# 32-query attention blocks, value matmuls in 32x32 tiles and an edge copy by DMA in a six-layer stage on eight cores

## The chip, the cores and the metric

The kernel runs on the eight cores of one Trainium2 chip, each on two of the sixteen sequences, with no traffic between cores. The metric is the device time of the slowest core in microseconds (us). Engines are named as in the profile: PE (TensorE), DVE (VectorE), ACT (ScalarE), POOL (GpSimd), SP (SyncE, which here only issues DMAs).

## The reference

Input is 16 x 256 x 128 in fp32. Four parts follow one another, each on a layer-normed input and added to the stream: a latent attention with 16 heads, six layers of local attention and feed-forward, a state space layer, and two more layers of local attention with a window of 64. The change is in the second part. Cut to what matters of it:

```python
DEPTH, HEADS, DIM_HEAD, WINDOW = 6, 16, 64, 32        # n = 256 tokens, dim 128
def local_attention(q, k, v):
    nw = n // w                                       # blocks of w = 32 queries
    bq, bk, bv = (t.reshape(b, h, nw, w, d) for t in (q, k, v))
    def look(t):                                      # keys of the block and of the one before it
        p = jnp.pad(t, ((0, 0), (0, 0), (1, 0), (0, 0), (0, 0)))
        return jnp.concatenate([p[:, :, :nw], p[:, :, 1:]], axis=3)
    bk2, bv2 = look(bk), look(bv)                     # 64 key slots for each query block
    mask = (it < jb) | (it > jb + w) | (jb == -1)
    sim = jnp.einsum('bhwie,bhwje->bhwij', bq, bk2) * 8.0
    attn = jax.nn.softmax(jnp.where(mask, -big, sim), -1)
    return jnp.einsum('bhwij,bhwje->bhwie', attn, bv2)
for i in range(DEPTH):
    x = attn_layer(shift_tokens(x), Wqkv[i], q_scale[i], k_scale[i], Wo[i]) + x   # l2norm, rotary, local attention, Wo
    x = ffn_layer(shift_tokens(x), ln_g[i], ln_b[i], W1[i], b1[i], W2[i], b2[i]) + x
```

## The kernel before

Everything is fp32 except the mask. A core's work in the six-layer stage (`Stage` "lb") is cut into 12 blocks: six layers times two sequences of 256 tokens. A block has two tiles of 128 tokens. Each engine runs its own list of steps, in an order written out by hand in the table `ORDER`, one list for PE, ACT, DVE and POOL; engines meet only in semaphores. A word such as `S1.2''` is step S of tile 1, part 2, and each mark ' stands for one block back: in round n of the loop it belongs to block n - 2. So two to three blocks are under way at once. A step waits for its inputs and for its output buffer, and everything behind it in its engine's list waits too.

PE's steps of a tile are: Q (`project`, six 128x512 projections, four for queries and keys, two for values), R (`turn_qk`, four groups of transposes of the rotated queries and keys), S (`scores`, four groups of four heads), P (`turn_p`, four groups of transposes of the probabilities), V (`values`, four groups), O (`turn_o`), W (`wo_tile`). For a whole block follow N and B (turns around the layer norm), F (`ff_in`), D (`ff_out`). A score group first writes the mask into a PSUM bank with a bf16 matmul of 512 columns and then adds, for each head, pieces of 64 queries by up to 96 keys: 64x64, 64x96 and in odd tiles 64x32 for keys of the tile before. Each head thus has 128 key slots. All heads of a group lie in the same half of the partitions (`head_of`), so they use the same half of the array's rows.

DVE takes the maximum over 128 slots and subtracts it (`less_max`, L885 and L888), ACT takes the exponential (`exp`, L648), PE turns the probabilities 128x128 (L1214), ACT copies them out of PSUM (`pT_store`), and PE multiplies them with V: two matmuls a head with all 128 key slots in the rows, one for each 64 queries. V of a tile is in `v_tile`; the first 64 queries of an odd tile need keys across the tile border and take them from `v_edge`, which ACT fills beside `v_tile` in `v_store`. DVE normalises (`normalise`, L899 and L904) with the sum that a column of ones in V yields.

Queries and keys take a longer way: ACT squares (L624), DVE sums and rotates (L868, L874, L875), POOL adds (a, L512), makes the inverse root of the norms (i, L519 and L492 to L499) and multiplies (m, L525), PE turns them (L1185). The feed-forward passes DVE (x, l, k, e, y), POOL (s) and ACT (n, g). The first projection of a block's next layer needs the stream that step y of the same sequence stores and step h shifts.

SP issues all weight loads of a layer in a row, each behind the wait for its buffer:

```python
                for L in range(c.LAYERS):
                    if L >= 1:
                        sp.wait_ge(c.tables, L)
                    load_rows(L)
                    if L >= 2:
                        sp.wait_ge(c.proj_full, (L - 1) * T * c.J)
                    load_qkv(L)
```

## Time and profile before

Median of three runs 942.61 us, from 939.05 to 944.49. The profiled execution is known by its span, from the first to the last instruction: 943.7 us on the slowest core, core 1; the eight cores lie between 934.2 and 943.7.

| | PE | DVE | ACT | POOL |
|---|---|---|---|---|
| busy, us | 804.1 | 563.0 | 495.4 | 414.3 |
| share of the span | 85% | 60% | 52% | 44% |
| instructions | 7162 | 1159 | 890 | 762 |

The six-layer stage runs from about 108 to 737 us, the two-layer stage with window 64 is the end of the kernel. A busy PE is not PE at its peak: matmuls overlap, and the times at which one step follows the next say more than the durations. An idle time is written behind a row in brackets, with the instruction that ended it. PEclk is the share of the full clock of 2.4 GHz that TensorE was granted; it takes the values 1.0 and 0.5 (1.2 GHz), and means lie between.

### The profile page before, as it was taken

The page shows a single profiled execution, that of the slowest core. Times are in us where ns is not written, and L with a number is a line of the kernel's source. Part 1 is how long each engine was busy: PE and PEld are TensorE (multiplying, and loading weights), DVE is VectorE, ACT ScalarE, POOL GpSimd, SP SyncE. Part 2 cuts the span into 40 slices and gives each one's busy share as a digit, 9 for nine tenths or more (in the row PEclk, how much of TensorE's full clock was granted, in tenths as well). Part 3 has the DMA queues.
Part 4 walks back from the last instruction along what each step waited for, and adds up shares of the span by engine and source line. Part 5 has one row for each costly group of instructions (what it writes and reads, how often), then busy time and mean ns, then how long its engine had stood idle before and what let it go on. Part 6 is the DMA issues. An engine that isn't in the chain of part 4 may idle for free.

```text
span 943.7 us, 18985 instructions; the slowest of 8 cores (934.2 to 943.7 us)
## 1 busy us (share of the span) xinstructions
PE 804.1 (85%) x7162; PEld 562.2 (60%) x7162; DVE 563.0 (60%) x1159; ACT 495.4 (52%) x890; POOL 414.3 (44%) x762
## 2 busy tenths in 40 slices
PE   3999669899999989898989898989887784698985
PEld 1888436566665757575757575756665472366663
DVE  2433356585766767666767575858564464476662
ACT  1555235565646565565656565656563441356652
POOL 2000174372828182737464554637270241655550
PEclk9999678999999999999999999999999795799997
DMA  6000120010101010011001000000000300100000
GB/s 166 27 1 1 34 90 2 1 68 24 29 2 68 16 37 2 7 63 44 9 1 68 23 25 1 1 1 3 1 2 1 89 1 24 50 1 2 1 2 11
DMA packets 18842, 23.61 MB, mean 25 GB/s; under 512 B 2968, under 2 KB 16320, under 8 KB 17984
## 3 DMA queue, kind: packets, MB, share of 16 engines
q1 hardware_dynamic: 18752, 22.40, 8.0%
q8 instruction: 58, 0.95, 0.4%
q14 instruction: 32, 0.26, 0.1%
HBM read 22.13 MB, written 0.26 MB: 24 GB/s over the span
## 4 chain that ended last, share of the span: by engine, by line
PE 66%; DVE 12%; POOL 10%; ACT 6%; issue 5%; DMA 1%; SPq 1%; POOLq 0%; DVEq 0%; ACTq 0%
PE sc L1054 16%; PE proj L1054 13%; PE ops L1054 10%; PE acc L1054 8%; PE turn L1214 5%; PE turn L1185 5%; PE turn L1054 3%; PE turn L1238 2%; POOL rcs L525 2%; DVE ssq L868 1%; ACT probT L563 1%; DVE rcs L874 1%; DVE rcs L875 1%; PE turn L1105 1%; PE acc L1058 1%
## 5 line engine op out<-in xcount | busy, mean ns | idle before, releaser
L512 POOL TENSOR_TENSOR rcs<-rcs 128x512 f32<-128x512 f32 x112 | 141.7, 1270 | 217.3 <-DVE rcs L875 215.7
L1054 PE MATMUL proj<-wqkv,hT 128*128 128x512 f32 x336 | 186.7, 648 | 14.0 <-DVE rcs L875 7.9
L1054 PEld LDWEIGHTS sc<-kT,region 64*64 64x64 f32 x2240 | 98.2, 136 | 34.5 <-issue 34.5
L1054 PE MATMUL sc<-kT,region 64*64 64x64 f32 (+3 forms) x2240 | 115.9, 239 | 0.0
L525 POOL TENSOR_TENSOR rcs<-rcs,inv 128x512 f32<-128x512 f32 x112 | 114.1, 1043 | 1.6
L563 ACT ACTIVATE probT<-turn 128x512 f32<-128x512 f32 x144 | 84.4, 595 | 37.2 <-PE turn L1214 35.8
L624 ACT ACTIVATE region<-proj 128x512 f32<-128x512 f32 x112 | 66.6, 594 | 61.7 <-PE proj L1054 61.6
L648 ACT ACTIVATE prob<-prob 128x512 f32<-128x512 f32 x112 | 70.3, 629 | 52.6 <-DVE prob L888 52.1
L868 DVE TENSOR_REDUCE ssq<-region 128x8 f32<-128x512 f32 x112 | 76.0, 678 | 35.6 <-ACT region L624 20.4
L885 DVE TENSOR_REDUCE nmax<-sc 128x4 f32<-128x512 f32 x112 | 76.7, 685 | 22.5 <-PE sc L1054 22.2
L1185 PE MATMUL turn<-ident,rcs 128*128 128x128 f32 x448 | 66.9, 289 | 22.5 <-POOL rcs L525 21.7
L1054 PEld LDWEIGHTS proj<-wqkv,hT 128*128 128x128 f32 x336 | 55.1, 198 | 50.7 <-issue 26.0
L888 DVE TENSOR_TENSOR prob<-sc,nmax 128x512 f32<-128x512 f32 x112 | 77.4, 691 | 3.8
L1054 PE MATMUL ops<-v_tile,probT 128*64 128x65 f32 x1344 | 76.5, 228 | 0.2 <-ACT probT L563 0.2
L1185 PEld LDWEIGHTS turn<-ident,rcs 128*128 128x128 f32 x448 | 50.0, 145 | 44.1 <-POOL rcs L525 40.5
L874 DVE TENSOR_TENSOR rcs<-proj,rots 128x512 f32<-128x512 f32 x112 | 76.1, 680 | 0.0
L875 DVE TENSOR_TENSOR rcs<-proj,rots 128x512 f32<-128x512 f32 x112 | 76.1, 679 | 0.0
L899 DVE RECIPROCAL rden<-ops 128x4 f32<-128x4 f32 x112 | 20.3, 181 | 86.6 <-PE ops L1054 86.6
L1214 PE MATMUL turn<-ident,prob 128*128 128x128 f32 x448 | 68.7, 281 | 1.1 <-ACT prob L648 0.8
L1054 PEld LDWEIGHTS ops<-v_tile,probT 128*64 128x64 f32 x1344 | 60.9, 137 | 10.8 <-issue 8.6
L1214 PEld LDWEIGHTS turn<-ident,prob 128*128 128x128 f32 x448 | 50.5, 141 | 25.7 <-issue 15.7
L1054 PE MATMUL turn<-xnT,w 128*128 128x256 f32 (+1 forms) x192 | 55.0, 420 | 12.2 <-issue 12.2
(181 smaller groups left out, 1309.0 us busy)
## 6 DMA issues: line engine op xcount, KB each, us to landing
wqkv<-in_L0f_wqkv SPq DMA_DIRECT2D x6, 1536.0 KB, 6.8
wo<-in_L0f_wo SPq DMA_DIRECT2D x6, 512.0 KB, 4.3
w<-in_L0f_w SPq DMA_DIRECT2D x6, 341.0 KB
wqkv<-in_L1f_wqkv SPq DMA_DIRECT2D x2, 768.0 KB, 7.0
rows<-in_lb_rows SPq DMA_DIRECT2D x6, 128.0 KB, 3.3
w<-in_L0f_w SPq DMA_DIRECT2D x6, 128.0 KB
w<-in_L1f_w SPq DMA_DIRECT2D x2, 341.0 KB
wo<-in_L1f_wo SPq DMA_DIRECT2D x2, 256.0 KB, 7.3
```

Of the source, the lines that this page charges most:

```text
L512: pool.tensor_tensor(rc[k % 4], rc[k % 4], rs[k % 4], ALU.add).then_inc(c.summed, 1)
L525: pool.tensor_tensor(v, v, f, ALU.mult).then_inc(c.roped, 1)
L563: return act.activation(out_, in_, ACT.Copy)
L648: act.activation(p, p, ACT.Exp).then_inc(c.p_ready, 1)
L868: dve.tensor_reduce(ssq[:, u % 2, 8 * j:8 * j + 8], sq[k % 2].rearrange("p (h d) -> p h d", d=HD), AX_X, ALU.add).then_inc(c.sum_ready, 1)
L874: dve.tensor_tensor(rc[k % 4].rearrange("p (h r d) -> p h r d", r=2, d=HD // 2), q, tab[0], ALU.mult)
L875: dve.tensor_tensor(rs[k % 4].rearrange("p (h r d) -> p h r d", r=2, d=HD // 2), q[:, :, ::-1, :], tab[1], ALU.mult).then_inc(c.rotated, 1)
L885: link(dve.tensor_reduce(nmax[k % 2][:], v, AX_X, ALU.max, negate=True))
L888: dve.tensor_tensor(prob[k % NP_][:].rearrange("p (h k) -> p h k", h=GH), v, nmax[k % 2][:].rearrange("p (h o) -> p h o", o=1).to_broadcas ...
L1054: return pe.matmul(o, l, r, start=start, stop=stop, skip_group_check=True)
L1185: last = pe.transpose(turn[j % 2][:, i * P:(i + 1) * P], rc[(u * QK + j) % 4][:, i * P:(i + 1) * P], ident[:])
L1214: last = pe.transpose(turn[g % 2][:, j * P:(j + 1) * P], prob[(u * c.G + g) % NP_][:, j * P:(j + 1) * P], ident[:])
```

## The change

All of it is in the six-layer stage; the two-layer stage (window 64) keeps its steps, its lists and its shapes.

Scores are computed for blocks of 32 queries with 64 key slots each (the block's own keys and the 32 before). A tile has one score step instead of four: two banks get the mask, and 16 heads x 4 query blocks follow, even heads into bank `sc[0]` and odd ones into `sc[1]`. DVE and ACT then handle two groups of 128x512 (eight heads of 64 slots) a tile instead of four. The probabilities are transposed by DVE in 32x32 pieces (step t, `turn_p_32`) from SBUF to SBUF; steps P and p are gone. A value group takes, for each head and each 32 queries, one matmul with the 32 keys before and one with the block's own, each with 32 rows, 32 stationary columns and 65 moving columns, on the diagonal pieces of the array; the four groups alternate between the bank `ops` and the two score banks. Since the keys before a block must lie in the same partitions as the block, V is needed moved by 32 partitions: `v_edge` now holds that, and SP makes it with a DMA inside SBUF (`shift_v`), two for an odd tile. SP's weight loads of layers 2 to 5 are placed between these shifts. The probability buffers are six as before, used two for the scores and four for the transposed ones. All four lists of the stage are written anew. The clearing of `v_edge` on POOL moves from the start to the part behind the stage.

```diff
     "lb": {
         "pe": """
-            S0.1'' S0.2'' Q1.4'' Q1.5'' P0.0'' S0.3'' V0.0'' P0.1'' Q0.0' P0.2'' V0.1'' Q0.1' P0.3'' V0.2'' R1.0'' R1.1'' V0.3''
+            Q1.5'' Q0.0' Q0.1' R1.0'' V0.0'' V0.1'' R1.1'' V0.2'' V0.3'' R1.2'' R1.3'' S1.0'' Q0.2' O0.0''
...
+def shifted(sems, u):
+    return sems[u % 2], (u // 2 + 1) * 16 * (1 + u % 2)
...
+        pbuf = [sb(f"pbuf{i}", [P, CHUNK]) for i in range(NP_ + 2)]
+        prob, probT = pbuf[0:NP_], pbuf[NP_:NP_ + 2]
+        bprob, bprobT = pbuf[0:2], pbuf[2:6]
...
+        o_bank = [ops, sc[0], ops, sc[1]]
...
+                def shift_v(u):
+                    i = u % 2
+                    sp.wait_ge(c.v_stored, (u + 1) * c.NQ)
+                    sp.dma_start(v_edge[i][QB:P], v_tile[i][0:P - QB]).then_inc(c.v_shifted[i], 16)
+                    if i == 1:
+                        sp.dma_start(v_edge[1][0:QB], v_tile[0][P - QB:P]).then_inc(c.v_shifted[i], 16)
...
+                if c.W == QB:
+                    for u in range(c.N * TS):
+                        shift_v(u)
+                        if u % T == 3 and 2 <= u // T + 2 < c.LAYERS:
+                            sp.wait_ge(c.tables, u // T + 2)
+                            load_rows(u // T + 2)
+                        if u % T == 2 and 2 <= u // T + 1 < c.LAYERS:
+                            load_late(u // T + 1)
...
                     if u >= 2:
                         act.wait_ge(c.o_full, (u - 1) * c.G)
+                        if c.W == QB:
+                            act.wait_ge(*shifted(c.v_shifted, u - 1))
...
+                    if c.W == QB:
+                        copy(v_tile[t % 2][:, heads, 0:HD], src).then_inc(c.v_stored, 1)
+                        return
...
+                def less_max_32(u, t, i):
+                    v = sc[i][:].rearrange("p (h k) -> p h k", k=2 * QB)
+                    dve.wait_ge(c.s_full, u + 1)
+                    if u >= 1:
+                        dve.wait_ge(c.s_less_max, 2 * u + i - 1)
+                    link(dve.tensor_reduce(nmax[i][:], v, AX_X, ALU.max, negate=True))
+                    if u >= 1:
+                        dve.wait_ge(c.pT_stored, 2 * (u - 1) + i + 1)
+                    dve.tensor_tensor(bprob[i][:].rearrange("p (h k) -> p h k", k=2 * QB), v,
+                                      nmax[i][:].rearrange("p (h o) -> p h o", o=1).to_broadcast([P, 8, 2 * QB]),
+                                      ALU.add).then_inc(c.s_less_max, 1)
+
+                def turn_p_32(u, t, i):
+                    dve.wait_ge(c.p_ready, 2 * u + i + 1)
+                    if u >= 2:
+                        dve.wait_ge(c.o_full, (u - 1) * c.G)
+                    dve.transpose(bprobT[(2 * u + i) % 4][:], bprob[i][:]).then_inc(c.pT_stored, 1)
...
+                def scores_32(u, t, _):
+                    if u >= 1:
+                        pe.wait_ge(c.o_ready, c.G * u)
+                    pe.wait_ge(c.qk_stored, (u + 1) * QK)
+                    for i in range(2):
+                        mm(sc[i][:], identb[:], mask[:, t % 2, :], stop=False)
+                    b, cols = tile_of(t)
+                    for h in range(c.H):
+                        r = slice(HD * (h % 2), HD * (h % 2) + HD)
+                        for n in range(P // QB):
+                            first = cols.start + QB * (n - 1)
+                            last = mm(sc[h % 2][QB * n:QB * (n + 1), (h // 2) * 2 * QB:(h // 2 + 1) * 2 * QB],
+                                      qT[r, h // 2, t * P + QB * n:t * P + QB * (n + 1)],
+                                      kT[r, h // 2, b, first:first + 2 * QB], start=False)
+                    last.then_inc(c.s_full, 1)
+
+                def values_32(u, t, g):
+                    pe.wait_ge(c.pT_stored, 2 * u + g % 2 + 1)
+                    if g == 0:
+                        pe.wait_ge(c.v_stored, (u + 1) * c.NQ)
+                        pe.wait_ge(*shifted(c.v_shifted, u))
+                        if u >= 1:
+                            pe.wait_ge(c.o_ready, u * c.G - 1)
+                    if g == 2:
+                        pe.wait_ge(c.o_ready, u * c.G + 1)
+                    bank = o_bank[g]
+                    for j in range(GH):
+                        h = head_of(g, j)
+                        for k in range(2):
+                            for n in range(P // QB):
+                                if k == 0 and n == 0 and t % 2 == 0:
+                                    continue
+                                q = slice(QB * n, QB * (n + 1))
+                                v = (v_edge if k == 0 else v_tile)[t % 2]
+                                lo = (h // 2 * 2 + k) * QB
+                                last = mm(bank[q, j * (HD + 1):(j + 1) * (HD + 1)], bprobT[(2 * u + h % 2) % 4][q, lo:lo + QB],
+                                          v[q, h, :], start=(k == 0 or (n == 0 and t % 2 == 0)), stop=(k == 1))
+                    last.then_inc(c.o_full, 1)
```

How the lists move is best seen on PE and DVE. On PE, in a round in the middle of the stage, this stood ahead of a rotary turn (`ident,rcs`): the last score group of an even tile, its value groups (`ops<-v_tile`) between turns of probabilities (`ident,prob`) and projections of the next block.

```order
L1054 MATMUL sc<-kT,region 64x64
L1054 MATMUL sc<-kT,region 64x96
L1054 MATMUL ops<-v_tile,probT 64x65 x8
L1214 MATMUL turn<-ident,prob 128x128 x4
L1054 MATMUL proj<-wqkv,hT 128x512
L1214 MATMUL turn<-ident,prob 128x128 x4
L1054 MATMUL ops<-v_tile,probT 64x65 x8
L1054 MATMUL proj<-wqkv,hT 128x512
L1214 MATMUL turn<-ident,prob 128x128 x4
L1054 MATMUL ops<-v_tile,probT 64x65 x8
L1185 MATMUL turn<-ident,rcs 128x128 x8
```

Now it is this, from the end of the feed-forward (`acc<-region,w`) to the start of the even tile's values, of which four rows are shown:

```order
L1116 MATMUL acc<-region,w 128x256 x2
L1116 MATMUL sc<-mask,identb 128x512 x2
L1116 MATMUL sc<-kT,region 32x64 x64
L1116 MATMUL proj<-wqkv,hT 128x512 x4
L1247 MATMUL turn<-ident,rcs 128x128 x4
L1116 MATMUL ops<-v_edge,pbuf 32x65 x3
L1116 MATMUL ops<-v_tile,pbuf 32x65 x4
L1116 MATMUL ops<-v_edge,pbuf 32x65 x3
L1116 MATMUL ops<-v_tile,pbuf 32x65 x4
```

The scores are one step right behind the feed-forward, four projections and one rotary turn stand between them and the values, and no turn of probabilities is left. In the same place on DVE, before: the maxima and subtractions (`nmax<-sc`, `prob<-sc,nmax`) alternate with rotations (`ssq`, `rcs`), the store of the stream (`xi_all`) and normalisations.

```order
L885 TENSOR_REDUCE nmax<-sc 128x4
L888 TENSOR_TENSOR prob<-sc,nmax 128x512
L868 TENSOR_REDUCE ssq<-region 128x8
L874 TENSOR_TENSOR rcs<-proj,rots 128x512
L875 TENSOR_TENSOR rcs<-proj,rots 128x512
L885 TENSOR_REDUCE nmax<-sc 128x4
L888 TENSOR_TENSOR prob<-sc,nmax 128x512
L943 SCALAR_TENSOR_TENSOR xi_all<-acc,vec,x 128x256
L885 TENSOR_REDUCE nmax<-sc 128x4
L888 TENSOR_TENSOR prob<-sc,nmax 128x512
L857 TENSOR_SCALAR hT<-xi_all 64x256
```

And after:

```order
L910 TENSOR_REDUCE ssq<-region 128x8
L916 TENSOR_TENSOR rcs<-proj,rots 128x512
L917 TENSOR_TENSOR rcs<-proj,rots 128x512
L1005 SCALAR_TENSOR_TENSOR xi_all<-acc,vec,x 128x256
L899 TENSOR_SCALAR hT<-xi_all 64x256
L940 TENSOR_REDUCE nmax<-sc 128x8
L943 TENSOR_TENSOR pbuf<-sc,nmax 128x512
L940 TENSOR_REDUCE nmax<-sc 128x8
L943 TENSOR_TENSOR pbuf<-sc,nmax 128x512
L952 STREAM_TRANSPOSE pbuf<-pbuf 128x512 x2
```

The two maxima of a tile now stand together behind the last rotation, the store and the shift, and the two transposes stand right behind them.

## Rows read from the trace of the kernel before

**Rows 1.** The page, busy time of each engine.

```profile
PE 804.1 (85%) x7162; PEld 562.2 (60%) x7162; DVE 563.0 (60%) x1159; ACT 495.4 (52%) x890; POOL 414.3 (44%) x762
```

**Rows 2.** Windows: stretch, busy us and count of each engine, granted clock, DMA.

```profile
105.00:115.00 10.00, 3.33 (x11) 1.94 (x11) 4.86 (x16) 0.60 (x2) 2.44 (x3) 0.50 0.09 15
400.00:450.00 50.00, 45.92 (x460) 31.25 (x459) 34.51 (x71) 29.87 (x53) 27.55 (x49) 1.00 0.17 54
```

**Rows 3.** Timeline of PE: start, us, line, operation, tiles, shapes, count.

```profile
399.96 0.38 PE L1054 MATMUL sc<-mask,identb 128*128 128x512 bf16 x1
400.27 0.88 PE L1054 MATMUL sc<-kT,region 64*64 64x64 f32 x16
401.08 0.69 PE L1054 MATMUL ops<-v_tile,probT 128*64 128x65 f32 x16
401.70 0.66 PE L1214 MATMUL turn<-ident,prob 128*128 128x128 f32 x4
402.19 1.02 PE L1054 MATMUL proj<-wqkv,hT 128*128 128x512 f32 x2
...
409.38 0.63 PE L1238 MATMUL turn<-ident,o_tok 128*128 128x128 f32 x4 [0.34 <-ACT region L563]
...
413.39 1.11 PE L1054 MATMUL sc<-kT,region 64*64 64x64 f32 x24
414.43 0.66 PE L1214 MATMUL turn<-ident,prob 128*128 128x128 f32 x4
...
450.69 0.69 PE L1054 MATMUL ops<-v_tile,probT 128*64 128x65 f32 x16
```

**Rows 4.** Timeline of PE, value group of an odd tile, of its sixteen records.

```profile
418.24 0.27 PE L1054 MATMUL ops<-v_edge,probT 128*64 128x65 f32 x1 [0.25 <-ACT probT L563]
418.25 0.27 PE L1054 MATMUL ops<-v_tile,probT 128*64 128x65 f32 x1
418.35 0.22 PE L1054 MATMUL ops<-v_edge,probT 128*64 128x65 f32 x1
...
418.41 0.22 PE L1054 MATMUL ops<-v_edge,probT 128*64 128x65 f32 x1
```

**Rows 5.** PE by form, even tile's score group: 400.25 to 401.06, then 400.95 to 401.05.

```profile
L1054 PE MATMUL sc<-kT,region 64*64 64x96 f32 x8 | 0.9, 249 | 0.0
L1054 PE MATMUL sc<-kT,region 64*64 64x64 f32 x8 | 0.7, 224 | 0.0
...
L1054 PE MATMUL sc<-kT,region 64*64 64x96 f32 x3 | 0.4, 243 | 0.0
```

**Rows 6.** Groups by line: count, busy us, mean ns, idle before.

```profile
L648 ACT ACTIVATE prob<-prob 128x512 f32<-128x512 f32 x112 | 70.3, 629 | 52.6 <-DVE prob L888 52.1
L885 DVE TENSOR_REDUCE nmax<-sc 128x4 f32<-128x512 f32 x112 | 76.7, 685 | 22.5 <-PE sc L1054 22.2
L888 DVE TENSOR_TENSOR prob<-sc,nmax 128x512 f32<-128x512 f32 x112 | 77.4, 691 | 3.8
```

**Rows 7.** Timeline of POOL: clearing of the edge tiles, and behind the stage.

```profile
3.41 0.95 POOL L470 MEMSET v_edge<- 128x1024 f32 x1
...
740.48 0.20 POOL L475 TENSOR_SCALAR rstd<-ln_mv 128x4 f32<-128x4 f32 x1 [1.97 <-DVE ln_mv L771]
```

**Rows 8.** DMA issues: count, KB each, median us from issue to landing.

```profile
wqkv<-in_L0f_wqkv SPq DMA_DIRECT2D x6, 1536.0 KB, 6.8
wo<-in_L0f_wo SPq DMA_DIRECT2D x6, 512.0 KB, 4.3
```

**Rows 9.** Timeline of a block's second half, by engine.

```profile
431.12 0.30 POOL L519 TENSOR_SCALAR ssq<-ssq 128x32 f32<-128x32 f32 x1
435.79 2.04 POOL L525 TENSOR_TENSOR rcs<-rcs,inv 128x512 f32<-128x512 f32 x2
...
442.21 0.67 DVE L868 TENSOR_REDUCE ssq<-region 128x8 f32<-128x512 f32 x1
443.99 0.68 DVE L885 TENSOR_REDUCE nmax<-sc 128x4 f32<-128x512 f32 x1
...
445.45 1.28 ACT L648 ACT_TABLE_LOAD   x1
```

More of the change, by code:

```diff
@@ L97, in __init__ @@
         self.QK = 2 * self.NQ
+        self.NS = heads * BLK // CHUNK if window == QB else self.G
         self.order, self.LAG = ORDER[tag], LAG[tag]
@@ L122, in __init__ @@
         self.v_stored = sem(f"{tag}_v_stored")
+        if window == QB:
+            self.v_shifted = [sem(f"{tag}_v_shifted{i}") for i in range(2)]
+        else:
+            self.p_turned = sem(f"{tag}_p_turned")
         self.s_full = sem(f"{tag}_s_full")
@@ L273, in build @@
         NP_ = 4
-        prob = [sb(f"prob{i}", [P, CHUNK]) for i in range(NP_)]
-        probT = [sb(f"probT{i}", [P, CHUNK]) for i in range(2)]
+        pbuf = [sb(f"pbuf{i}", [P, CHUNK]) for i in range(NP_ + 2)]
+        prob, probT = pbuf[0:NP_], pbuf[NP_:NP_ + 2]
+        bprob, bprobT = pbuf[0:2], pbuf[2:6]
         a_nmax = [sb(f"a_nmax{i}", [P, 2]) for i in range(A_BANKS)]
-        nmax = [sb(f"nmax{i}", [P, GH]) for i in range(2)]
+        nmax = [sb(f"nmax{i}", [P, 8]) for i in range(2)]
         rden = [sb(f"rden{i}", [P, A_HEADS]) for i in range(2)]
@@ L429, in load_vec, with load_late @@
                     sp.dma_start(vec[:, L % 2], c.vec[L]).then_inc(c.w_ff[L % 2], 16)
-                for L in range(c.LAYERS):
-                    if L >= 1:
-                        sp.wait_ge(c.tables, L)
-                    load_rows(L)
+                def load_late(L):
                     if L >= 2:
@@ L540, in _ @@
             pool.wait_ge(s.m_x, 1)
-            pool.memset(m_cin[:, :, :, 0:XP], 0.0).then_inc(s.m_zeroed, 1)
+            pool.memset(m_cin[:, :, :, 0:XP], 0.0).then_inc(s.zeroed, 1)
+            for v in v_edge:
+                pool.memset(v[:, :, 0:HD], 0.0)
+                pool.memset(v[:, :, HD:HD + 1], 1.0).then_inc(s.ones_set, 1)
             layer_norm_factor(3)
@@ L645, in exp @@
                 def exp(u, t, g):
-                    act.wait_ge(c.s_less_max, u * c.G + g + 1)
-                    p = prob[(u * c.G + g) % NP_][:]
+                    k = u * c.NS + g
+                    act.wait_ge(c.s_less_max, k + 1)
+                    p = (bprob[g] if c.W == QB else prob[k % NP_])[:]
                     act.activation(p, p, ACT.Exp).then_inc(c.p_ready, 1)
@@ L847, in layers @@
                 dve.wait_ge(consts, 32)
+                slots = 2 * QB if c.W == QB else P
                 for i in range(2):
-                    link(dve.tensor_copy(mask[:, i, :].rearrange("p (h k) -> p h k", h=GH),
-                                         maskf[:, i:i + 1, :].to_broadcast([P, GH, P])))
+                    link(dve.tensor_copy(mask[:, i, :].rearrange("p (h k) -> p h k", k=slots),
+                                         maskf[:, i:i + 1, 0:slots].to_broadcast([P, CHUNK // slots, slots])))
                 def shift(n, _):
@@ L1279, in ff_out @@
                         last.then_inc(c.w2_full, 1)
-                TILE_STEPS = {"Q": project, "R": turn_qk, "S": scores, "P": turn_p, "V": values, "O": turn_o, "W": wo_tile}
+                narrow = c.W == QB
+                TILE_STEPS = {"Q": project, "R": turn_qk, "S": scores_32 if narrow else scores, "P": turn_p,
+                              "V": values_32 if narrow else values, "O": turn_o, "W": wo_tile}
                 BLOCK_STEPS = {"N": ln_turn, "B": ln_back, "F": ff_in, "D": ff_out}
@@ L1418, in _masks @@
 def _masks(np, window):
+    if window == QB:
+        i, slot = np.arange(128)[:, None] % QB, np.arange(2 * QB)[None, :]
+        band = (slot < i) | (slot > i + QB)
+        first = band | ((slot < QB) & (np.arange(128)[:, None] < QB))
+        two = np.stack([np.where(first, -1e30, 0.0), np.where(band, -1e30, 0.0)], 1)
+        return np.ascontiguousarray(np.concatenate([two, two], 2).astype(np.float32))
     row = np.arange(128)[:, None]
```

59 lines of the change are left out of this document (32 added, 27 removed).

## The prediction

> **What bounds the kernel now.** First the busy line of the page: TensorE 85% of the span, the next engine 60% [rows 1]. Then a stretch of 50 us in the middle of the six-layer stage, where one block of 256 tokens goes by: PE 45.92 us busy, DVE 34.51, ACT 29.87, POOL 27.55, clock fully granted [rows 2]. The same step, the first value group of an even tile, starts at 401.08 and again at 450.69 [rows 3]: one block costs 49.61 us. So the order of steps is periodic, TensorE is idle in 3.7 to 4 us of a period, and what TensorE gets rid of is gained as far as no other chain fills it up. Twelve blocks pass (six layers, two sequences).
>
> **What TensorE sheds.** From one start to the next on PE: a score group of an even tile is 1.12 us (mask at 399.96, values at 401.08), one of an odd tile 1.35 (0.31 of mask, and 413.39 to 414.43), a turn of probabilities 0.49 to 0.53 (401.70 to 402.19), a value group 0.62 (401.08 to 401.70) [rows 3]. A block has one even and one odd tile of four groups each: scores 4 x 1.12 + 4 x 1.35 = 9.9 us, turns 8 x 0.52 = 4.2, values 8 x 0.62 = 5.0, together 19.1 us.
>
> **What TensorE gets.** Every fp32 matmul is two records, each with its weight load; I call this a pair. Before, a block has 4 x 16 + 4 x 24 = 160 score pairs and 128 value pairs. After, scores have 2 x 16 heads x 4 query blocks x 2 = 256 and values 256 (odd tile) + 224 (the even tile skips its first block's earlier keys) = 480. 288 pairs become 736, each on a smaller piece of the array. The question of this case is whether pieces run side by side.
> The trace shows that they do for two pieces. In an odd tile's value group the edge half and the tile half of the queries start 0.01 us apart or less, and each half starts a new matmul of 65 columns every 0.057 us [rows 4]. In a score group the 64-column records are busy 0.7 us and the 96-column ones 0.9, in a stretch of 0.88 [rows 3, 5]; at its end only three of 96 columns are left although the last head's 64-column matmuls come ahead of them in the program [rows 5], so one half had run ahead of the other. Each piece is a queue of its own, at 0.057 us for 65 columns.
> Values: a group works on four diagonal pieces (keys of 32 partitions to queries of 32 partitions), 4 heads x 2 key blocks x 2 = 16 pairs each: 16 x 0.057 = 0.92 us, and 0.08 for the start, 1.0. Eight groups: 8.0 us. Scores: heads alternate between the two halves of the rows, query blocks take the four column pieces: eight queues of 16 pairs, 0.92 us, and two masks at 0.31 (399.96 to 400.27 [rows 3]), start and drain 0.1: 1.65 a tile, 3.3 a block. TensorE gets 11.3 us, and sheds 7.8 net.
> What no row shows is more than two pieces at once, and pairs closer than 0.057 / 2 = 0.029 us on average [rows 4]; the sum needs 0.014 in values and 0.007 in scores. Bounds: the best is that just worked out; the worst with two queues, 736 x 0.029 + 1.2 of masks = 22.5 us; with one queue 736 x 0.057 + 1.2 = 43. I take the best, as the nearest rows show queues that don't wait for each other. The break-even on TensorE is (19.1 - 1.2) / 736 = 0.024 us a pair.
> On the order of starts: rows 5 show a half that runs ahead. The Trainium skill, page "TensorE: Matmul & The Clock Gate", Part 3, The mechanism, has only weight loads overtake and matmuls start and end strictly in program order; with both records of a matmul next to each other in the program that is the first rival's time below, and the trace of this kernel speaks against it.
>
> **VectorE.** Four max/subtract couples of 0.685 + 0.691 a tile become two, and two 32x32 transposes of 128x512 come in [rows 6]: per block -4 x 1.38 + 4 x t. The transpose is in no row. Nearest are the 128x512 instructions, 0.68 to 0.69; lower bound half of that, 0.34, upper bound twice, 1.37. I take 0.69: VectorE goes from 34.5 to 31.8 us, below the new period, so this counts only in chains.
> **ScalarE** loses eight copies of turned probabilities, four exponentials of 0.629 [rows 6] and four edge copies a block; it is the third in load, and what it sheds is worth nothing but the waits named below. **GpSimd** keeps its work; its two clears of the edge tiles (0.95 each) move behind the stage, into a wait of 1.97 us for VectorE's statistics [rows 7]: about 0.1 us.
> **SyncE.** A tile's V now goes to its edge buffer by DMA, 96 x 4160 bytes (390 KB). Not in the trace; the 512 KB load lands in 4.3 us, the 1.5 MB one in 6.8 [rows 8]. I take 4, up to 12 where it queues behind both loads. Even tiles' V is stored 20 us ahead of its use, odd tiles' some 14: hidden, 0; if it were late, the price is the rest, at most once a layer. SyncE's later weight loads wait for things of the layer before, long done; the queue behind a waiting shift are those loads, and the first projection of the next layer needs them 15 to 18 us after issue: 0, else 12 us less that.
>
> **The new chains.** A walk along the new order with these durations, from the end of the output projection. Up to the rotary turns nothing changes: POOL's root chain, 431.12 to 435.79, then a product of 1.02, half of a row of two, releases the turn [rows 9]. The feed-forward ends about 0.8 us earlier, since 1.1 us of scores leave that stretch, but VectorE's last rotation (442.21 to 443.99) [rows 9] and the store of the stream now stand ahead of the first maximum. (1) Scores of tile 0, two maxima (2.75), and a table load of 1.28 ahead of the exponential [rows 9], exponential 0.63, transpose 0.69; beside it TensorE has three to four projections. And POOL's root chain (4.7) and product (1.05) after that last rotation hold the rotary turn that stands ahead of the values. I get 1.2 us of idle TensorE. (2) Scores of tile 1 wait for the copy of the last rotary turn: 0.6, where the step in that place, an output turn, waited 0.34 (409.38 [rows 3]): 0.3 more. (3) From scores of tile 1 to its values: 2.75 + 0.69 + 0.2 of signals = 3.6 against 2.9 of projections and output turns: 0.7. The wait for turned probabilities, 0.25 at 418.24 [rows 4], goes. New waits: 1.2 + 0.3 + 0.7 - 0.25, 1.9 us, bounds 0 and 5 (if the transpose takes 1.37, 1.4 of it).
> Net per block: 7.8 - 1.9 = 5.9. Over twelve blocks, the half-filled first and last included, since each has the same steps: 71 us. Against the profiled span of 943.7 that is 873; the median of the runs shown lies 1.1 lower, so 872.
>
> **Rivals.**
> R1, slower: pairs go out no closer than 0.024 to 0.029 us, for starts in program order or for the rate of issue. Place: every value group and score step; point: 0.024 us. At 0.029 TensorE gets 22.5 + 0.8 of starts for 19.1, +4.2, and about 1 of the waits stays: +5.2 a block, 12 blocks +62: 1005. For: that no row is closer than 0.029, the closest steady rate of rows 4 and 5. Against: the half that ran ahead [rows 5], and starts 0.01 apart [rows 4]. At 0.015 in scores and 0.02 in values it is 256 x 0.015 + 480 x 0.02 + 2 = 15.4, saving 3.7 less 1.5: 915, faster still; this is a case of its own.
> R2, slower: the four value pieces take their rows from four different quarters and write one bank, and that may make them wait for one another. Values would be 480 x 0.057 = 27.4 for 5.0, less 6.6 and 4.2 shed in scores and turns: +11.6 a block, 1082. Pieces that run side by side in rows 4 and 5 take the same rows, so they say nothing for or against. The Trainium skill, page "TensorEngine Tiling (Array Packing)", Gotcha 1: PSUM Pressure, says that different row tiles can't use one PSUM bank at the same time; scores keep to it (one bank for each row half), values don't.
> R3: the clock. In the stretch it is 1.00; before the stage, at 105 to 115 with TensorE 3.33 of 10 us busy, it is 0.50, that is 1.2 GHz [rows 2]. Value groups that fill four of sixteen pieces might be met by the low level: 8.0 more in values, +1.5 or more a block: 955 to 1000.
> R4: the change doesn't tell in the end, since POOL's chain or the recurrence through the feed-forward ends last anyway: within 0.5%, 943. Against: POOL 27.55 and DVE 31.8 of 43.7.
>
> **Chances.** Forecast 0.56 (own range 850 to 900); the middle case, 900 to 937, 0.15; R4 0.04; R1 0.13; R2 0.05; R3 0.07. A measurement of this kernel tells 0.5% (4.7 us) from no change. Faster 0.71, same 0.04, slower 0.25. For 8 in 10 I take the forecast, the middle case, R4 and the low end of R3: 850 to 960.
>
> **What would show it.** Value records of 32 rows busy about 8 us a block, a group at 1.0 us from start to start, four of them starting within 0.03 us: right; 1.9 a group: R1; 3.7: R2. A score step at 1.65 from mask to the next step. Transposes at 0.69. A period of 43.7 between like value groups. PEclk at 9 through the stage. No idle of PE released by the edge buffer's DMA. Wrong is the forecast if the period is over 45.5 or if idle PE in a period is over 8 us.

## The result and the profile after

The changed kernel takes 949.75 us (median of 20 runs, 943.44 to 968.09), the kernel before 944.79 (20 runs beside it). The ratio is 1.005 with a 95% interval of 1.0027 to 1.0073: slower by half a per cent, where 872 us and a gain were forecast. Nothing of the 71 us arrived. Times here and below are medians over all executions; in some executions the cores of one half of the chip show a lower clock and take longer, and ratios and intervals leave those out, so that the ratio of the last run below (light padding) rests on two of its six.

The page of after (core 5, span 942.4) has these lines for busy time, granted clock, instruction fetches (queue q8) and the chain that ended last:

```profile
PE 762.9 (81%) x12106; PEld 538.9 (57%) x12106; DVE 532.3 (56%) x1111; ACT 390.8 (41%) x698; POOL 412.9 (44%) x762
PEclk9999699887878899888877899999899795799998
q8 instruction: 96, 1.57, 0.7%
PE 57%; DVE 14%; issue 10%; POOL 9%; ACT 8%; DMA 0%; SPq 0%; POOLq 0%; DVEq 0%; ACTq 0%
```

The page of before has, beside [rows 1], these:

```profile
PEclk9999678999999999999999999999999795799997
q8 instruction: 58, 0.95, 0.4%
PE 66%; DVE 12%; POOL 10%; ACT 6%; issue 5%; DMA 1%; SPq 1%; POOLq 0%; DVEq 0%; ACTq 0%
```

TensorE is indeed less busy, 762.9 us against 804.1, with 12,106 matmul records in place of 7,162. Three things stand beside it: the clock digits are no longer 9 throughout the stage, the chain has 10% of "issue" (time in which the engine waited for nothing that the profile shows) in place of 5%, and 96 packets of instructions were fetched in place of 58.

The pieces of the value groups do what was forecast. The timeline of TensorE on core 5 (start, us, line, operation, tiles, shapes, count, idle before), scores and then values of an odd tile:

```profile
403.46 0.68 PE L1116 MATMUL sc<-mask,identb 128*128 128x512 bf16 x2 [0.78 <-ACT kT L596]
404.08 1.57 PE L1116 MATMUL sc<-kT,region 64*32 64x64 f32 x128
405.58 1.34 PE L1116 MATMUL proj<-wqkv,hT 128*128 128x512 f32 x2
...
409.11 0.34 PE L1116 MATMUL ops<-v_edge,pbuf 32*32 32x65 f32 x8
409.25 0.33 PE L1116 MATMUL ops<-v_tile,pbuf 32*32 32x65 f32 x8
...
410.19 0.32 PE L1116 MATMUL sc<-v_edge,pbuf 32*32 32x65 f32 x8
...
411.79 0.31 PE L1116 MATMUL ops<-v_edge,pbuf 32*32 32x65 f32 x5
412.98 0.26 PE L1116 MATMUL ops<-v_edge,pbuf 32*32 32x65 f32 x2 [0.88 <-issue]
```

A value group is 1.08 us (409.11 to 410.19, granted clock 0.81), 64 pairs in four pieces at 16.9 ns a pair; on core 3 at full clock it is 14 ns (below), just what [rows 4] gave for four queues. So value pieces wait for each other neither by the order of starts (R1) nor by the bank (R2). 128 score records take 1.5 us, 11.7 ns each, and 11.0 at full clock: faster than R1, but not the 7 that eight queues side by side would give. What holds them at 11 was not followed. In the last rows a group stops after five of eight records for 1.2 us with no semaphore to wait for. In before such stops add up to 0.1 us a period on average.

Core 3, full clock, 0.11 us from eight records to the next eight, and in the same place a stop of its own:

```profile
450.70 0.32 PE L1116 MATMUL ops<-v_edge,pbuf 32*32 32x65 f32 x8
450.81 0.32 PE L1116 MATMUL ops<-v_tile,pbuf 32*32 32x65 f32 x8
...
451.26 0.32 PE L1116 MATMUL ops<-v_tile,pbuf 32*32 32x65 f32 x8
452.56 0.25 PE L1116 MATMUL ops<-v_edge,pbuf 32*32 32x65 f32 x2 [0.88 <-issue]
```

The second new thing is the clock. Windows of two cores of one die in the same stretch (busy us and count of each engine, granted clock, DMA share, GB/s), core 0 and then core 3:

```profile
250.00:276.00 26.00, 23.06 (x548) 16.98 (x543) 16.05 (x38) 7.31 (x14) 7.09 (x10) 0.81 0.02 5
```

```profile
250.00:276.00 26.00, 20.17 (x553) 14.87 (x545) 16.10 (x38) 7.88 (x16) 8.95 (x15) 1.00 0.07 18
```

Before, all cores have 1.00 there but for single short stretches at 0.50. After, 0.81, a level between the two of 1.2 GHz (0.50) and 2.4 GHz (1.00), is granted in long stretches, 306 of the 570 us between 150 and 720 on cores 4 and 5, some 150 on 6 and 7, 245 on 0 and 1, none on 2 and 3; in other executions it is other pairs; and the stretches at 0.50 add up to 41 us on a core where before had 6.

**The account.** From the first output projection of one block to that of the next there are 11 periods on each of 8 cores. Over these 88 periods of after, a least-squares fit gives: period = 67.1 - 22.1 x granted clock + 0.96 x stall, where stall is the time in which a score or value step has started and then issues nothing. The terms, with the means of the trace:

| | us a period | x 12 |
|---|---|---|
| period before (clock 1.00, stall 0.1) | 49.7 | |
| after at full clock, no stall | 45.0 | -56 |
| clock 0.91 in place of 1.00 | +2.0 | +24 |
| stall 2.96 us | +2.8 | +34 |
| period after | 49.85 | +2 |

A fit is no proof that stall or clock are causes; that is what the experiments are for.

**Where TensorE stops.** One reading of the trace of after speaks for the supply of instructions by itself. Number everything that TensorE takes from its stream in order: matmuls, weight loads and the semaphore instructions between them, 24,752 on a core. On six cores (0, 1, 3, 5, 6 and 7; two others have lost records) there are 140 gaps of over 0.7 us between neighbouring records of one score or value step in the stage. All 140 come at the same place of the count modulo 256: ahead of number 188, 444, 700 and so on. An instruction packet of q8 holds 16 KB, and 96 of them, at 256 instructions each, are 24,576, nearly the whole stream. So TensorE stops where one packet ends and the next has not come, whatever step that is. What else is in the way (waits, columns, the mix of shapes) would not keep to such a count.

### The profile page after: what moved, and what is told of

Read it like the earlier page. It is cut to its first block, busy times and chain, and to the rows that moved or that the text cites. A ratio compares the mean times of both kernels' runs of the same rounds, so it can differ in the third digit from the quotient of the medians.

```text
span 942.4 us, 28405 instructions; the slowest of 8 cores (929.7 to 942.4 us)
## 1 busy us (share of the span) xinstructions
PE 762.9 (81%) x12106; PEld 538.9 (57%) x12106; DVE 532.3 (56%) x1111; ACT 390.8 (41%) x698; POOL 412.9 (44%) x762
## 4 chain that ended last, share of the span: by engine, by line
PE 57%; DVE 14%; issue 10%; POOL 9%; ACT 8%; DMA 0%; SPq 0%; POOLq 0%; DVEq 0%; ACTq 0%
PE sc L1116 15%; PE proj L1116 10%; PE ops L1116 10%; PE acc L1116 9%; PE turn L1116 5%; PE turn L1247 4%; PE turn L1341 2%; ACT region L596 2%; DVE pbuf L952 1%; POOL rcs L555 1%; PE acc L1120 1%; DVE nmax L940 1%; DVE ssq L910 1%; PE turn L1167 1%; DVE rcs L916 1%
## 5 line engine op out<-in xcount | busy, mean ns | idle before, releaser
L1116 PE MATMUL ops<-v_edge,pbuf 32*32 32x65 f32 (+1 forms) x1408 | 58.9, 229 | 18.1 <-DVE pbuf L952 10.3
L689 ACT ACTIVATE pbuf<-pbuf 128x512 f32<-128x512 f32 x64 | 39.1, 627 | 70.7 <-DVE pbuf L943 66.0
L1116 PE MATMUL sc<-kT,region 64*32 64x64 f32 (+2 forms) x3392 | 57.6, 236 | 10.8 <-issue 10.8
L1116 PE MATMUL ops<-v_tile,pbuf 32*32 32x65 f32 (+1 forms) x1728 | 65.9, 228 | 0.2 <-issue 0.2
L1116 PEld LDWEIGHTS sc<-kT,region 64*32 64x32 f32 (+1 forms) x3392 | 48.9, 112 | 29.3 <-issue 29.1
L1116 PE MATMUL sc<-v_tile,pbuf 32*32 32x65 f32 x1536 | 58.9, 228 | 8.4 <-issue 8.4
L1116 PEld LDWEIGHTS ops<-v_edge,pbuf 32*32 32x32 f32 (+1 forms) x1408 | 41.2, 113 | 36.7 <-DVE pbuf L952 23.9
L596 ACT ACTIVATE oT<-turn 128x512 f32<-128x512 f32 (+1 forms) x60 | 33.1, 574 | 68.9 <-PE turn L1341 66.2
L1116 PEld LDWEIGHTS turn<-xnT,w 128*128 128x128 f32 (+1 forms) x192 | 38.6, 215 | 35.2 <-issue 28.0
L1116 PE MATMUL acc<-oT,wo 128*128 128x128 f32 x448 | 58.6, 294 | 0.0
```

The source lines that it names most:

```text
L596: return act.activation(out_, in_, ACT.Copy)
L689: act.activation(p, p, ACT.Exp).then_inc(c.p_ready, 1)
L1116: return pe.matmul(o, l, r, start=start, stop=stop, skip_group_check=True)
```

## The experiments

Three theories. T1: instructions don't arrive fast enough, and dense stretches of small matmuls run dry (T1a: because the fetches queue behind data; T1b: by themselves). T2: the lower clock took the gain. T3: the new waits through VectorE and ScalarE did. Each run is shown with its time and its ratio to the kernel before on the same chip, and "stall" and "period" are means over the same 88 periods of its profile.

**Values without the earlier keys.**

```diff
-                        for k in range(2):
+                        for k in range(1, 2):
...
```

> The value matmuls of each query block with its earlier 32 keys are left out, 224 of 480 value pairs a block of 256 tokens (the attention then sees only its own block's keys). Theory T1 (instruction supply: the stalls inside value and score groups come where TensorE has used up what was fetched): value groups fall from 1.08 to 0.55 us (8 x 0.5 = 4.0 us a period), the stalls inside groups from 1.1 to 6.4 us a period to under 1, together 6 us x 12: 880. Theory T2 (the granted clock of 0.81 and the more frequent 0.5 are what the gain went to, stalls are small): the 4.0 us come off and the clock rises from 0.87 to 0.93, 15 us by the slope of 254 us per unit of clock that the 160 core spans of the changed kernel show: 887, stalls as before. Theory T3 (new waits of the chains through VectorE and ScalarE bound the period): the value groups' time turns into idle time of TensorE, 935 or more.

Measured: 887.54 us, ratio 0.938 (0.934 to 0.942). The period falls by 4.7 us to 45.1: value steps from 8.3 to 4.5 us, stall from 2.96 to 1.39. The clock did not rise (0.91). The value steps' 3.8 us x 12 are 46 us and the stall's 1.6 x 12 are 19; of these 65, 62 came off against after. The time itself is T2's 887 and not T1's 880, but T2 had it from a clock that rises and stalls that stay, and neither is so: the parts are T1's, each smaller than it expected.

**Zeros as operands.**

```diff
-                                      qT[r, h // 2, t * P + QB * n:t * P + QB * (n + 1)],
+                                      zq[r, QB * n:QB * (n + 1)],
...
-                                          v[q, h, :], start=(k == 0
+                                          zv[q, :], start=(k == 0
```

> Same instructions, waits and shapes, but score matmuls take a stationary of zeros and value matmuls move zeros (but for the column of ones): the attention gives zero. If the clock of 0.81 comes from the power that the small matmuls draw by their data (T2a), its stretches go, the mean clock is 0.93 or more, and the time is 15 us less: 935. If the clock answers to activity alone, or if stalls and waits are the cause (T1, T3), clock and time stay within 0.5% of 950.

Measured: 942.88 us, ratio 0.996 (0.993 to 0.999), by the ratios 0.9% under after, 9 us. Mean clock of the periods 0.94 in place of 0.91; 0.81 is left for about 150 us on four cores, where after has it on six and longer. It is no accident of one profile: over the executions that the ratios count, the mean clock of the whole kernel is 0.915 to 0.927 here, 0.877 to 0.907 in after and 0.947 to 0.951 in before. Stall does not fall (3.2). So the data of the small matmuls are part of what brings the lower clock, and this part costs 9 us; the rest of it stays. The Trainium skill, page "TensorE: Matmul & The Clock Gate", Part 1, tells of a peak-current limit that takes a whole die to 13/16 once three of its cores run dense matmuls, and not with zeroed operands. The 0.81 and its lessening with zeros agree; that it is the whole die does not agree, as cores 2 and 3 kept 1.00 while 0 and 1 had 0.81.

**Small DMAs.**

```diff
-sp.dma_start(v_edge[i][QB:P], v_tile[i][0:P - QB])
+sp.dma_start(v_edge[i][QB:QB + 1, 0:1], v_tile[i][0:1, 0:1])
...
-                                v = (v_edge if k == 0 else v_tile)[t % 2]
+                                v = v_tile[t % 2]
...
+                    if L >= 2:
+                        sp.dma_start(wqkv[0:1, L % 2, 0:CHUNK], c.wqkv[L][0:1, 0:CHUNK]).then_inc(c.w_qkv[L % 2], 16)
+                        return
```

> The shift of V and the weight loads of layers 2 to 5 move a few hundred bytes instead of 390 KB and 1.5 MB (values use the tile itself for its earlier keys; weights of layers 2 to 5 are mostly those of layers 0 and 1); waits and TensorE's instructions stay. T1a (instruction fetches queue behind data on the same DMA engines): stalls inside groups fall by half or more, above all the periods of 4 to 6 us of stall between 476 and 660, 1.5 to 2 us x 12: 928. T1b (each fetch is late by itself, data or not): stalls stay and the time is within 0.5% of 950. T2 and T3: also unchanged.

Measured: 948.69 us, ratio 1.001 (0.997 to 1.004). Stall 2.6. Traffic falls from 33.6 to 11.9 MB and the time stays: T1b. Fetches are late by themselves, and the shifted V costs nothing.

**33 columns a value matmul.**

```diff
-last = mm(bank[q, j * (HD + 1):(j + 1) * (HD + 1)], bprobT...
-          v[q, h, :], ...
+last = mm(bank[q, j * (HD + 1) + 32:(j + 1) * (HD + 1)], bprobT...
+          v[q, h, 32:], ...
```

VectorE's normalisation copies the half that is left twice, so that its work stays.

> Each value matmul moves 33 columns instead of 65 (half of each head's dimensions and the ones; the half is copied twice), with the same number of instructions. If columns set the pace of value groups (16.7 ns a pair for 65 columns in four pieces is the pieces' own rate), a group falls from 1.08 to 0.6 us, 8 x 0.45 = 3.6 us a block, 43 us in all: 907. If the number of instructions sets it (score pairs were 11.7 ns apart, so 64 pairs need 0.75 us), a group stays at 0.75 or more and stalls inside groups grow by what is gained: 925 to 950.

Measured: 953.42 us, ratio 1.009 (1.005 to 1.013). The value steps do shorten, from 8.3 to 5.2 us a period, and nothing is won: stall grows from 3.0 to 4.8, the output projection behind them from 3.8 to 4.7, and the clock falls to 0.89, with 118 us at 0.50 on a core. The timeline of core 3:

```profile
407.84 0.27 PE L1122 MATMUL sc<-v_edge,pbuf 32*32 32x33 f32 x8
...
410.34 0.26 PE L1122 MATMUL ops<-v_edge,pbuf 32*32 32x33 f32 x2 [1.42 <-issue]
...
411.80 1.97 PE L1347 MATMUL turn<-ident,o_tok 128*128 128x128 f32 x8
413.56 4.49 PE L1122 MATMUL acc<-oT,wo 128*128 128x128 f32 x32
```

Groups run ahead and then stand before the same instructions: here too all 180 gaps of over 0.7 us on those six cores come at number 188 modulo 256, and they are longer. Less work with as many instructions gives no time; fewer instructions, as in the first experiment, gave more than their own time.

**One half step moved.**

```diff
-V1.0'' V1.1'' V1.2'' V1.3'' O1.0'' O1.1'' W0.0'' W1.0''
+V1.0'' V1.1'' W0.0'' V1.2'' V1.3'' O1.0'' O1.1'' W0.1'' W1.0''
```

W0.0 and W0.1 are now the two halves of tile 0's output projection.

> One step moved: the first half of the output projection of tile 0 (16 pairs in about 1.1 us, few instructions for their time) stands between the second and third value group of tile 1, where the stall of 1.1 to 1.4 us falls in every period; its second half stays behind the output turns. Supply theory (T1: instructions arrive 256 at a time no closer than 3.3 us, the spacing of the fetches in the trace, and the 512 of the four value groups of tile 1 ask for them in 4.3 us): the stall goes, about 1 us x 12 periods: 938. If the total of instructions of the stretch from the values of tile 0 to the output projection sets its length and not their order, or if the stall is a wait that the profile does not show, it only moves: 950.

Measured: 928.00 us, ratio 0.980 (0.978 to 0.982). The same instructions, the same arithmetic, 22 us less than after and 17 less than before. Core 3, odd tile's values; the group of the half step is the third row:

```profile
405.05 0.34 PE L1116 MATMUL ops<-v_edge,pbuf 32*32 32x65 f32 x8
...
407.07 0.32 PE L1116 MATMUL sc<-v_tile,pbuf 32*32 32x65 f32 x8
407.32 1.35 PE L1116 MATMUL acc<-oT,wo 128*128 128x128 f32 x8
408.60 0.34 PE L1116 MATMUL ops<-v_edge,pbuf 32*32 32x65 f32 x8
...
410.62 0.32 PE L1116 MATMUL sc<-v_tile,pbuf 32*32 32x65 f32 x8
410.87 1.58 PE L1341 MATMUL turn<-ident,o_tok 128*128 128x128 f32 x8
```

No group of this tile stops any more: the third starts 1.28 us after the half step and the four run through. Elsewhere stops remain, 66 of over 0.7 us on the six cores in place of 140. Stall falls from 2.96 to 1.63 a period (16 us in 12 periods), the mean clock rises from 0.91 to 0.95 (by the fit 10 us); together that is a little more than the 22 measured. The expectation had only the first of the two.

**One projection moved.**

```diff
-S1.0'' Q0.2' O0.0''
+Q0.2' S1.0'' O0.0''
```

> One step moved: the third projection of the next block stands ahead of the scores of tile 1, whose wait for the last stored turn of keys (0.78 to 0.83 us a period) it covers. If waits of this kind are what is left of the gain (T3), 0.6 x 12 = 7 us less: 942. If the chain from these scores to the values of tile 1 (two maxima, exponential, transpose) ends last, what is gained ahead of the scores is waited ahead of the values: 950.

Measured: 948.55 us, ratio 0.999 (0.997 to 1.002). The medians are 1 us apart; by the ratios this kernel is 0.6% (5 us) under after, close to T3's 7. Its profile does not say where these would come from: the wait for the stored keys (0.78 at 403.46 above) is covered, but the idle time outside stalls is not less (6.0 us a period, 5.9 in after), the stall stays at 3.0, and the mean period is 49.7 for 49.85. The clock over the executions that the ratios count is 0.903 for 0.893, which by the fit is some 3 of the 5 us. So waits of this kind are worth a few us at most, and are not where the gain went.

**Values in bf16, and scores too.**

```diff
-copy(v_tile[t % 2][:, heads, 0:HD], src)
+copy(bv_tile[t % 2][:, heads, 0:HD], src)
...
-act.activation(p, p, ACT.Exp)
+act.activation(bp[g][:], p, ACT.Exp)
```

`bv_tile` and `bp` are bf16. The second kernel also stores this stage's `qT` and `kT` as bf16.

> Probabilities and V are stored as bf16, so each value matmul is one pair instead of two, and the shifted V is half the bytes. 240 value pairs a block fewer, as in the kernel without earlier keys (224), so by T1 the time is at or under its 887.5: values 8.3 to 4 us and stalls from 3.0 to 1.4 a period or less, 880. By T3 no more than the 4 us of the value groups comes off, 900; if a bf16 pair is longer than an fp32 one, more.

> As the kernel with bf16 values, and queries and keys are stored as bf16 as well, so that scores are 128 pairs a block in place of 256. By T1 another 1.4 us of score time and 0.5 of stall a period: 857. By T3 (VectorE's chain and POOL's chain are the bound once values are cheap) within 5 us of the kernel with bf16 values alone.

Measured: 881.83 us, ratio 0.934 (0.931 to 0.937), and 880.76, ratio 0.930 (0.928 to 0.933). Values in bf16 take 2.5 us a period in place of 8.3, stall 1.5. The scores in bf16 take another 2.0 off (3.3 to 1.3) and half the stall, and the period stays at 44.5. Here T3 is right: this kernel is bound by something else. The chain of the page for values alone, and for both:

```profile
PE 42%; POOL 21%; DVE 18%; issue 9%; ACT 8%; SPq 1%; DMA 0%; POOLq 0%; DVEq 0%; ACTq 0%
```

```profile
PE 49%; POOL 22%; DVE 13%; issue 7%; ACT 7%; DMA 1%; SPq 1%; POOLq 0%; DVEq 0%; ACTq 0%
```

GpSimd is 21 to 22% of it, where it was 9% after. In a fit of their own the period follows the clock far less (-6.7 us a unit for values alone, in place of -22.1, and for both less too), at a clock that is as low (0.89 and 0.86). This is R4 of the prediction, met at 44.5, half a us a period below the floor of 45.0 of the account. These two round what the other kernels keep in fp32; they beat both kernels in time, by a choice of precision that the change did not make.

**Both together.**

> Values in bf16 and half an output projection between the second and third value group of tile 1. T1 alone: the stalls left in the kernel with bf16 values (1.5 us a period) shrink by 1 us, 870. If that kernel is bound by the chains through VectorE and GpSimd already (its period does not follow the clock, 7 us per unit against 22): 880 as before.

The diff is that of the moved half step upon the kernel with bf16 values. Measured: 888.04 us, ratio 0.940 (0.937 to 0.942): 6 us slower than bf16 values alone. Stall did fall, 1.5 to 0.9, and the period grew from 44.6 to 44.9. An order made for instruction supply can cost where another chain is the bound. Which wait costs the 6 us was not followed.

**The rate by itself.** Behind the changed kernel's last step on TensorE:

```diff
+for bank, cols, n_mm in ((sc[0], 8, 2048), (sc[1], 64, 2048), (proj[0], 128, 1024)):
+    for i in range(n_mm):
+        q = slice(QB * (i % 4), QB * (i % 4) + QB)
+        mm(bank[q, 0:cols], identb[q, q], identb[q, 0:cols])
...
+for i in range(1024):
+    q = slice(QB * (i % 4), QB * (i % 4) + QB)
+    mm(acc[q, 0:64], ident[q, q], ident[q, 0:64])
```

> The changed kernel, and behind its last step on TensorE 2048 matmuls of 32x32 pieces in bf16 (one pair each) that move 8 columns, 2048 that move 64, 1024 that move 128, 64 of the whole array with 512 columns, and 1024 in fp32 (two pairs each) that move 64. The disputed rate by itself. T1: whatever the columns, a pair (two instructions) costs what the closest fetches of the trace allow, 3.3 us for 256 instructions, 26 ns a pair: 53 us for the first 2048, 53 us for the second, 27 us for the 1024 of 128 columns, 53 us for the fp32 ones. If pairs can be had at the 11.7 ns that score steps show for as long as one likes, the first takes 24 us or less. This run says nothing on the kernel's own time, which is some 200 us longer by it.

Measured from the records of core 7: 26.8 ns a pair with 8 columns, 28.9 with 64, 29.4 with 128, 27.6 for fp32 pairs of 64. The timeline, three bursts of 8 columns, then one of 64 in fp32:

```profile
952.93 1.18 PE L1116 MATMUL sc<-identb 32*32 32x8 bf16 x128 [2.56 <-issue]
956.67 1.18 PE L1116 MATMUL sc<-identb 32*32 32x8 bf16 x128 [2.56 <-issue]
960.14 1.18 PE L1116 MATMUL sc<-identb 32*32 32x8 bf16 x128 [2.29 <-issue]
...
1109.88 1.99 PE L1116 MATMUL acc<-ident 32*32 32x64 f32 x128 [1.49 <-issue]
```

TensorE does exactly 128 pairs, that is 256 matmul and weight-load instructions, in 1.2 us and then stands still until 3.5 to 3.75 us after the last burst began. Columns and type change the length of the burst, hardly the spacing. Each burst begins at number 188 modulo 256 of the stream, as the stops in the stage do. The instruction fetches in the window of the first 2048 matmuls (4,096 instructions in 54.7 us):

```profile
q8 instruction: 14, 0.23, 1.7%
```

The packets are 16 KB each, so an instruction is 64 bytes. In the stage of after packets start no closer than 3.2 us, 4.8 as the median; in before 4.1 and 11. The expected 26 ns a pair came out at 27 to 29 for all four. The windows, stretch by stretch (8, 64, 128 columns, whole array, fp32):

```profile
943.50:998.20 54.70, 18.62 (x2038) 17.32 (x2040) 0.00 (x0) 0.00 (x0) 0.00 (x0) 0.51 0.03 9
998.30:1057.50 59.20, 30.23 (x2065) 27.66 (x2058) 0.00 (x0) 0.00 (x0) 0.00 (x0) 0.50 0.02 5
1057.60:1087.60 30.00, 17.74 (x1037) 16.29 (x1025) 0.00 (x0) 0.00 (x0) 0.00 (x0) 0.89 0.02 4
1087.80:1101.70 13.90, 13.67 (x64) 6.04 (x64) 0.00 (x0) 0.00 (x0) 0.00 (x0) 1.00 0.00 1
1102.10:1158.50 56.40, 32.93 (x2047) 30.43 (x2048) 0.00 (x0) 0.00 (x0) 0.00 (x0) 0.97 0.02 4
```

The 64 matmuls of the whole array with 512 columns leave no gap, 13.67 us busy of 13.90; with their weight loads they are 128 instructions, half a packet, at 217 ns a pair. The granted clock is 0.51 and 0.50 in the first two windows and 0.89 and 0.97 in the third and fifth, though TensorE stands behind every burst in all four: the rate of supply, 27 to 29 ns a pair, does not follow the clock.

**The same 256 instructions, in two places.**

```diff
+def tiny(bank):
+    for i in range(32):
+        q = slice(QB * (i % 4), QB * (i % 4) + QB)
+        mm(bank[q, 0:1], identb[q, q], identb[q, 0:1])
...
+                    if t % 2:
+                        tiny(bank)
...
+                    if c.W == QB and (t % 2, j) in ((0, 4), (0, 5), (1, 0), (1, 1)):
+                        tiny(proj[job % 2])
```

The first condition stands in the value step (dense), the second in the projection step (light).

> Added: 32 matmuls of one column in bf16 ahead of each value group of tile 1, 256 instructions a period, overwritten by the group. T1: a fetch more where fetches are late: 3.3 us x 12 = 40 us more, 990. If instructions are not short there, only their own issue counts, 128 pairs at 6 to 12 ns or 0.8 to 1.5 us a period: 960 to 968.

> The same 256 instructions a period, 32 matmuls of one column each ahead of four projections beside the feed-forward, where instructions are long. T1: fetched ahead, so that they cost their own issue at most: 0.8 to 1.5 us a period, and less where the projection waits anyway: 955 to 965, 25 us or more below the kernel that has them in the value groups. If instructions cost the same wherever they stand, both kernels take the same time.

Measured: dense 1002.68 us, ratio 1.059 (1.055 to 1.062); light 939.97, ratio 0.986 (0.981 to 0.991). Both fetch 108 packets where after fetches 96, one more for each of the twelve blocks. The same work and the same number of instructions differ by their place alone: by 63 us in the medians, 7.2% or 68 us in the ratios. Dense costs 53 us over after, more than the 40 of one fetch a period (3.3 x 12), and the clock falls from 0.91 to 0.86. Light misses its expectation on the other side: 10 us under after by the medians, 1.9% or 18 us by the ratios, where 5 to 15 over was expected. The added instructions are in the projections' steps (12.3 to 13.2 us), stall is as before (2.93), idle time outside stalls falls from 5.9 to 5.1, and the clock is 0.96 in place of 0.91, with 25 us at 0.50 on a core in place of 41. By the fit the clock is -1.1 us a period; the mean period falls by 0.95, from 49.85 to 48.9. The executions of the light kernel scatter from 926 to 954 us; the one of 926.43 has 0.936 to 0.947 on all eight cores. Tiny matmuls where TensorE stood idle go with a higher granted clock; that they are its cause was not shown, as this is the only run that adds them there, and which cores get 0.81 changes from one execution to the next.

## Why the prediction was wrong

**The step that failed** is "TensorE gets 11.3 us, and sheds 7.8 net", as a sum that has no term for the supply of instructions. It priced pairs by how fast pieces of the array take them, and R1's bound by how closely starts may follow; no term asked how fast instructions come. The sum added 448 pairs a block (412 net of the turns and masks that go, over 800 instructions), and the break-even of 0.024 us a pair lies below the 0.027 that pairs cost when they come straight from the fetch. What saves the change from R1's 1005 is that only part of a period is that dense: stalls cost 2.8 us a period, 34 us in all.

**The clock.** "PEclk at 9 through the stage" was wrong. R3 had a lower clock, at 0.07, from one window at 0.50 before the stage [rows 2], and a time of 955 to 1000 with it on value groups only. It came as two things, long stretches at 0.81, which no row of before has, and many short ones at 0.50; together 2.0 us a period, 24 us. Fewer stalls went with a higher clock (the moved half step), and zero operands too. The Trainium skill's limit named above would have been a reason for a rival of its own, as eight cores run this kernel; the rows of before, at 1.00 on all of them, spoke against it.

**By its other steps.**

- Shed 19.1 us: in the periods of before at full clock scores take 9.6, value groups 4.95, and turns of probabilities 4.1 (all turns by the identity 10.6 a period, 6.5 after): 18.6, or 0.5 less.
- Values 8.0 us a block: 7.76 at full clock. Right, and so is "four queues" read from [rows 4].
- Scores with masks 3.3: 3.7, low by 0.4, but by two errors: the matmuls were put at 1.84 (two tiles of 0.92) and take 2.82, 11 ns a pair where eight free queues would need 7; the masks were put at 1.24 and take 0.90.
- Transpose 0.69: 0.70 as the mean. Right:

```profile
L952 DVE STREAM_TRANSPOSE pbuf<-pbuf 128x512 f32<-128x512 f32 x48 | 32.7, 700 | 21.4 <-ACT pbuf L689 20.3
```

- The shift 4 us and hidden: 3.5, and the small DMAs show that it costs nothing. The weight load of [rows 8] lands in 9.1 in place of 6.8, with no cost either.

```profile
v_edge<-v_tile SPq DMA_DIRECT2D x24, 390.0 KB, 3.5
wqkv<-in_L0f_wqkv SPq DMA_DIRECT2D x6, 1536.0 KB, 9.1
```

- New waits 1.9: idle time outside stalls went from 4.4 us a period to 5.9 as the mean of after, and to 6.7 in its seven periods at full clock, so 1.5 to 2.3 more. Near in sum, though not place by place: 0.75 ahead of the values and 0.78 ahead of the scores of tile 1 were seen, and the moved projection shows that such a wait mostly moves when it is covered.
- Period 43.7: the best measured is 46.1 and the fit's floor 45.0. Floor to forecast 1.3 us, x 12 = 16; with 24 and 34 that is 74 of the 78 us between 872 and 950. The floor alone would have been some 888.
- R4, that other chains end last, came true only once values were cheaper still, at 44.5 a period.
- R1 named "the rate of issue" beside the order of starts, but priced it in every group, from the closest records of before. Its 0.029 us is what the burst later showed for a steady supply (0.027 to 0.029); the 288 pairs a block of before hardly ever emptied that supply, so its rows could not show the difference between a short group and a long one.

What stays open: what holds score pairs at 11 ns; why 0.81 comes to one pair of cores and not to another of the same die; why light padding raised the clock; and the 6 us of the last bf16 order. A version in fp32 that puts the half step and short work in the idle places together was not tried.

## What to carry to other kernels

Count instructions as well as columns. Here TensorE is given 256 instructions (128 pairs) every 3.3 to 3.7 us; where a stretch of small matmuls asks for more than it has been given ahead, it stalls as "issue" inside its steps, and halving the columns wins nothing. Put long matmuls between short ones: one half projection moved was worth 22 us, where the change as it stood was worth none. A stop of this kind is known by its place: count TensorE's instructions, and see whether the stops fall 256 apart.

## What the runs showed of the hardware

- Four 32x32 pieces with rows from different quarters write one PSUM bank side by side at 14 ns a pair (full clock). The prediction's rival R2, and the rule that it cites, had them wait for each other; here they do not.
- Instructions come in packets of 16 KB, 256 instructions, and TensorE's stand 3.5 to 3.75 us apart in a steady burst, at a granted clock of 0.50 as at 0.97. In the stage every stop of over 0.7 us inside a step falls on the end of a packet, and cutting the data traffic from 33.6 to 11.9 MB does not change that.
- A granted clock of 0.81 is shared by pairs of cores (0 and 1, 4 and 5, 6 and 7 in the profile of after), not by a whole die, and eases, without going, when the small matmuls' operands are zero.
